# Cross-attention over keys less the last one, with the last quarter of the queries placed ahead of the first scores

**Trace summary.** How to read it: one execution, slowest core, us unless ns; L and a number is a source line. 1 busy time by engine, 2 the same in 40 slices (tenths; PEclk the granted TensorE clock), 3 DMA queues, 4 the chain that set the end, 5 groups by cost and what they waited for, 6 DMA issues and landing times.

```text
span 91.5 us, 1788 instructions; the slowest of 8 cores (89.4 to 91.5 us)
## 1 busy us (share of the span) xinstructions
PE 85.3 (93%) x643; PEld 73.7 (81%) x643; DVE 61.9 (68%) x148; ACT 59.6 (65%) x143; POOL 34.2 (37%) x37
## 2 busy tenths in 40 slices
PE   4999998999999999999999999978999999999980
PEld 1339888879999999999989786653798988999970
DVE  1263177399998797797855375785999962886750
ACT  5030054299597598988999994669999913836530
POOL 3000767319805599700000008899996000000000
PEclk9999999999999999999999999999999999999999
DMA  1989999999999854997100000000000000000001
GB/s 36 222 236 254 316 292 306 313 351 366 275 310 343 228 91 59 255 287 215 59 0 0 0 0 0 0 7 0 0 0 0 0 0 0 0 7 0 0 4 57
DMA packets 4376, 11.19 MB, mean 122 GB/s; under 512 B 496, under 2 KB 1552, under 8 KB 3856
## 3 DMA queue, kind: packets, MB, share of 16 engines
q1 hardware_dynamic: 4368, 11.08, 42.0%
HBM read 10.95 MB, written 0.13 MB: 121 GB/s over the span
## 4 chain that ended last, share of the span: by engine, by line
PE 77%; ACT 8%; DVE 7%; DMA 3%; issue 2%; DVEq 0%; ACTq 0%
PE ps L405 22%; PE ps L689 8%; PE ps L625 8%; PE ps L397 6%; PE ps L398 5%; PE ps L634 4%; PE ps L537 4%; PE ps L451 4%; PE ps L492 3%; DMA rows<-in_rows 3%; PE ps L715 2%; ACT qk_hi L742 2%; ACT ps L750 2%; ACT w L774 1%; PE ps L496 1%
## 5 line engine op out<-in xcount | busy, mean ns | idle before, releaser
L742 ACT CAST qk_hi<-ps 128x512 fp32r<-128x512 f32 x8 | 4.3, 589 | 10.5 <-PE ps L451 10.5
L750 ACT ACTIVATE ps<-ps,neg_max 128x257 f32<-128x257 f32 x16 | 7.4, 465 | 3.2 <-DVE neg_max L977 3.2
L1005 DVE SCALAR_TENSOR_TENSOR zT<-last_probs,rows,ps 128x256 f32<-128x256 f32 x16 | 7.0, 477 | 3.7 <-PE ps L405 3.7
L359 POOL TENSOR_SCALAR w<-w_raw,sign 128x2048 fp32r<-128x2048 f32 x1 | 2.0, 1967 | 16.9 <-DVE w_raw L1023 16.9
L314 POOL TENSOR_TENSOR ctx_lo<-ctx_raw,ctx_hi 128x512 fp32r<-128x512 f32 x4 | 5.1, 1278 | 8.0 <-ACT ctx_hi L780 8.0
L625 PE MATMUL ps<-driven,tri_b 128*128 128x256 f32 x32 | 7.5, 384 | 0.5 <-DVE driven L1093 0.5
L689 PE MATMUL ps<-h,w 128*128 128x256 f32 x64 | 7.8, 282 | 0.0
L689 PEld LDWEIGHTS ps<-h,w 128*128 128x128 f32 x64 | 7.7, 188 | 0.0
L625 PEld LDWEIGHTS ps<-driven,tri_b 128*128 128x128 f32 x32 | 5.8, 190 | 2.3 <-issue 1.7
L405 PE MATMUL ps<-ctxT_hi,qk_hi 128*128 128x258 f32 x32 | 7.3, 308 | 0.3 <-DVE qk_lo L970 0.3
L970 DVE TENSOR_TENSOR qk_lo<-ps,qk_hi 128x512 fp32r<-128x512 f32 x8 | 5.2, 685 | 3.0 <-ACT qk_hi L742 3.0
(11 more groups left out here) (154 smaller groups left out, 236.6 us busy)
## 6 DMA issues: line engine op xcount, KB each, us to landing
a_rows<-in_a_rows SPq DMA_DIRECT2D x1, 1536.0 KB, 13.6
ctxT_raw<-in_ctxT SPq DMA_DIRECT2D x4, 258.0 KB, 8.4
wq<-in_wq SPq DMA_DIRECT2D x4, 256.0 KB, 5.2
ctx_raw<-in_ctx SPq DMA_DIRECT2D x4, 256.0 KB, 10.6
wv<-in_wv SPq DMA_DIRECT2D x1, 1024.0 KB, 13.2
wo<-in_wo SPq DMA_DIRECT2D x1, 1024.0 KB, 15.7
k<-in_k SPq DMA_DIRECT2D x1, 1024.0 KB, 18.8
wkT<-in_wk SPq DMA_DIRECT2D x2, 256.0 KB, 6.0
```

The costliest lines, as they stand in the source:

```text
L742: act.copy(query_keys_place(qk_hi, i // 2, i % 2), query_keys_in_bank(i // 2, i % 2).rearrange("p c b j q -> p c (b j) q")) \
L750: last = act.activation(exps, exps, ACT.Exp, bias=neg_max[:, u % PB, gi:gi + 1], accum_out=row_sum[:, u % PB, gi:gi + 1])
L1005: last = dve.scalar_tensor_tensor(zT[:, c, half * H // 2:(half + 1) * H // 2, b * L:(b + 1) * L], last_probs[u % 2][:].rearrange("p (h q) ...
```

**Timings so far.**

| What | Value |
|---|---|
| Median of 3 runs | 93.29 us (92.32 to 93.36) |
| The profiled execution's own time | 93.31 us |
| Its span on the slowest core (core 7) | 91.5 us (89.4 to 91.5 over the cores) |
| TensorE busy | 85.3 us, 93% of the span |
| VectorE busy | 61.9 us, 68% |
| ScalarE busy | 59.6 us, 65% |
| GpSimd busy | 34.2 us, 37% |
| Chain that ended last | TensorE 77%, ScalarE 8%, VectorE 7%, DMA 3% |

**Computes.**

```python
# x: 32 x 32 x 256, ctx: 32 x 257 x 256, 16 heads of 64
q = (layernorm(x) @ Wq + bq)                       # per head
k, v = ctx @ Wk + bk, ctx @ Wv + bv
probs = softmax(einsum('bhqd,bhkd->bhqk', q, k) / sqrt(64), axis=-1)
z = einsum('bhqk,bhkd->bhqd', probs, v)
x = x + z @ Wo + bo
```

**Modification.**

- Context rows are taken less the last key's row (on GpSimd, after the last row has been loaded onto all 128 partitions, 128 KB for each sequence); the weighted context then is the sum over 256 keys plus the last row itself. The turned probabilities of the last key and their copies are gone. Banks of the weighted context now alternate between 6 and 7.
- The fourth group of queries stands ahead of the scores of unit 0, which are no longer cut by it; VectorE scales these queries ahead of the fourth low part of the query-keys.
- In the first norm, the copy of the turned x moves from ScalarE to VectorE, the clearing of the operand for keep-awake matmuls from VectorE to GpSimd, and the keep-awake matmuls are set otherwise.
- Three later tiles (wc, skip, x1c) share the memory of the loaded last rows.

```diff
+BEFORE_CONTEXT = {"ctxT2": 0, "ctxT3": 1, "ctx1": 2, "ctx2": 3}
...
             for dst, src in loads:
                 sync.dma_start(dst, ins[src]).then_inc(sig[f"{src}_in"], 16)
+                if src in BEFORE_CONTEXT:
+                    b = BEFORE_CONTEXT[src]
+                    sync.dma_start(last_rows[:, b], ins[f"last{b}"].partition_broadcast(P)).then_inc(sig[f"last{b}_in"], 16)
...
+            pool.memset(idle[:], 0.0).then_inc(sig["idle_set"], 1)
             pool.memset(eps[:, 0:1], EPS)
...
+            def by_key_difference(b):
+                pool.wait_ge(sig[f"ctx{b}_in"], 16)
+                pool.wait_ge(sig[f"last{b}_in"], 16)
+                pool.tensor_tensor(ctx_raw[:, b], ctx_raw[:, b], spread(last_rows[:, b], 1, KC), ALU.subtract) \
+                    .then_inc(sig["ctx_diff"], 1)
...
             for b in range(TB - 1):
                 by_channel(b)
+            by_key_difference(0)
             by_key_low(0)
+            by_key_difference(1)
             by_channel(TB - 1)
-            for b in range(1, TB):
+            by_key_low(1)
+            for b in range(2, TB):
+                by_key_difference(b)
                 by_key_low(b)
...
             keep_awake(WARM[0], 0)
+            keep_awake(1, 0, 2 * P)
...
             last.then_inc(sig["x_turned"], 1)
-            keep_awake(WARM[1], 0)
             pe.wait_ge(sig["var1_ready"], 1)
             pe.transpose(bank(7, P), mv[:, 0, 0:1].to_broadcast([P, P]), ident).then_inc(sig["mean1_turned"], 1)
-            keep_awake(WARM[2], 0, 2 * P)
+            keep_awake(WARM[1], 0)
             pe.wait_ge(sig["rstd1_ready"], 1)
             pe.transpose(bank(6, P), rstd[:, 0:1].to_broadcast([P, P]), ident).then_inc(sig["rstd1_turned"], 1)
-            keep_awake(WARM[3], 0)
+            keep_awake(WARM[2], 0)
+            keep_awake(WARM[3], 0, P)
...
-                for gi in range(2):
-                    last = pe.transpose(last_turned_place(u)[:, gi * P:(gi + 1) * P],
-                                        pr[:, gi, SK - 1:SK].to_broadcast([P, P]), ident)
-                last.then_inc(sig["last_turned"], 1)
...
             query_keys(1)
-            scores(0, [0])
             queries(3, 6, 2)
-            scores(0, [1])
+            scores(0)
             query_keys(2)
...
-            act.wait_ge(sig["x_turned"], 1)
-            act.copy(xT[:].rearrange("p c n -> p (c n)"), bank(5, D)).then_inc(sig["xT_ready"], 1)
             act.wait_ge(sig["eps_set"], 1)
             inverse_deviation(0)
...
-            def last_probabilities(u):
-                act.wait_ge(sig["last_turned"], u + 1)
-                if u >= 2:
-                    act.wait_ge(sig["zT_ready"], u - 1)
-                act.copy(last_probs[u % 2][:], last_turned_place(u)).then_inc(sig["last_ready"], 1)
...
             def by_key_high(b):
-                act.wait_ge(sig[f"ctx{b}_in"], 16)
+                act.wait_ge(sig["ctx_diff"], b + 1)
                 act.copy(ctx_hi[:, b], ctx_raw[:, b]).then_inc(sig["ctx_hi"], 1)
...
             statistics(0, x_in)
+            dve.wait_ge(sig["x_turned"], 1)
+            dve.tensor_copy(xT[:].rearrange("p c n -> p (c n)"), bank(5, D)).then_inc(sig["xT_ready"], 1)
...
-                    last = dve.scalar_tensor_tensor(
+                    last = dve.tensor_scalar(
                         zT[:, c, half * H // 2:(half + 1) * H // 2, b * L:(b + 1) * L],
-                        last_probs[u % 2][:].rearrange("p (h q) -> p h q", q=L),
-                        last_key[:, b * DC + c:b * DC + c + 1],
-                        bank(context_bank(u), 2 * P, c * 2 * P).rearrange("p (h q) -> p h q", q=L), ALU.mult, ALU.add)
+                        bank(context_bank(u), 2 * P, c * 2 * P).rearrange("p (h q) -> p h q", q=L),
+                        last_key[:, b * DC + c:b * DC + c + 1], None, ALU.add)
...
             query_keys_low(2)
+            queries(3, 6, 2)
             query_keys_low(3)
-            queries(3, 6, 2)
```

More of the change, by code:

```diff
@@ L41 @@
 CH = NS // NCH
-WARM = [5, 1, 1, 1, 3, 3]
+WARM = [5, 1, 1, 1, 3]
 EPS = 1e-5
@@ L57 @@
 eps_set ident_zero ident_set idle_set xb_ready a_ready a_rows_ready diag_ready wout_mean wout_c_ready bout_mean skip_ready wx_mean_ready wx_c_ready wx_turned wx_ready wc_summed wc_first wc_second
-ctxT_hi ctxT_lo ctx_hi ctx_lo
+ctxT_hi ctxT_lo ctx_diff ctx_hi ctx_lo last0_in last1_in last2_in last3_in
 x_turned xT_ready stats1_ready var1_ready ln1_ready rstd1_ready mean1_turned rstd1_turned xc1T_ready x1T_ready q_summed bq_ready q_ready qk_summed qk_hi qk_lo
-scores_ready max_ready exp_done inv_ready probs_ready p_turned last_turned pT_hi pT_lo last_ready z_summed zT_ready
+scores_ready max_ready exp_done inv_ready probs_ready p_turned pT_hi pT_lo z_summed zT_ready
 o_summed oT_ready attn_summed x1_ready stats2_ready var2_ready ln2_ready rstd2_ready shift2_ready xn2_ready xn2_in_psum x1b_ready
@@ L168, in perceiver_block @@
         pT_hi, pT_lo = turned[:2], turned[2:]
-        last_probs = [sb(f"last_probs{i}", [P, 2 * P]) for i in range(2)]
+        (last_rows,), in_last_rows = region("last_rows", TB * D, [("last_rows", [P, TB, D])])
         (zT,), in_zT = region("weighted_context", DC * H * P, [("zT", [P, DC, H, P])])
@@ L176, in perceiver_block @@
         a_rows, diag = in_ctx_raw([("a_rows", [P, 3, DC, NCH, P], F32), ("diag", [P, DC, NCH, P], F32)])
-        wc = sb("wc", [P, DC, D])
+        wc, skip, x1c = in_last_rows([("wc", [P, DC, D], F32), ("skip", [P, D], F32), ("x1c", [P, D], F32)])
         wout_c = sb("wout_c", [P, DC, D])
@@ L181, in perceiver_block @@
         bout_mean = sb("bout_mean", [P, 1])
-        skip = sb("skip", [P, D])
-        x1c = sb("x1c", [P, D])
         x1, x1b, xn2, sp, delta, rx1T, rT, tri_b = in_ctx(
@@ L215, in perceiver_block @@
         ps = stack.enter_context(nc.psum_tensor("ps", [P, 8, 512], F32))
-        Z, Z_END, LAST = 6, 3, 7
+        Z_BANK = [6, 7]
         X2T_BANK = [2, 3]
@@ L256, in context_bank @@
         def context_bank(u):
-            return Z_END if u == UNITS - 1 else Z
-        def last_turned_place(u):
-            return bank(LAST, 2 * P, (u % 2) * 2 * P) if u else bank(5, 2 * P, 2 * P)
+            return Z_BANK[u % 2]
         def bank(i, n=512, at=0):
@@ L483, in turn_probs @@
                 pe.wait_ge(sig["probs_ready"], u + 1)
-                if u <= 1:
-                    queries_left(6 + 2 * u)
+                if u == 0:
+                    queries_left(6)
                 if u >= 1:
                     pe.wait_ge(sig["pT_lo"], KC * u)
-                    pe.wait_ge(sig["last_ready"], u)
                 pr = probs[u % PB]
@@ L492, in turn_probs @@
                         last = pe.transpose(turned_place(u, k)[:, gi * P:(gi + 1) * P], pr[:, gi, k * P:(k + 1) * P], ident)
-                    if u or k == 0:
-                        last.then_inc(sig["p_turned"], 1)
-                for gi in range(2):
-                    last = pe.transpose(last_turned_place(u)[:, gi * P:(gi + 1) * P],
-                                        pr[:, gi, SK - 1:SK].to_broadcast([P, P]), ident)
-                last.then_inc(sig["last_turned"], 1)
+                    last.then_inc(sig["p_turned"], 1)
             def weighted_context(u):
                 b, half = unit(u)
-                if u == 0:
-                    queries_left(7)
+                if u <= 1:
+                    queries_left(7 + u)
                 if half == 0:
@@ L506, in weighted_context @@
                 pe.wait_ge(sig["pT_lo"], KC * (u + 1))
[L507 to L510, removed]
+                if u >= 2:
+                    pe.wait_ge(sig["zT_ready"], u - 1)
                 for c in range(DC):
@@ L758, in probs_high @@
                 for k in range(KC):
[L759 to L762, removed]
+                    act.wait_ge(sig["p_turned"], KC * u + k + 1)
                     act.copy(pT_hi[u % 2][:, k].rearrange("p g n -> p (g n)"), turned_place(u, k)) \
                         .then_inc(sig["pT_hi"], 1)
-            def last_probabilities(u):
-                act.wait_ge(sig["last_turned"], u + 1)
-                if u >= 2:
-                    act.wait_ge(sig["zT_ready"], u - 1)
-                act.copy(last_probs[u % 2][:], last_turned_place(u)).then_inc(sig["last_ready"], 1)
             def second_weights(c):
@@ L793, in _ @@
                     probs_high(0)
-                    last_probabilities(0)
                 exponentials(s, 0)
@@ L798, in _ @@
                 exponentials(s, 1)
-                if s > 1:
-                    last_probabilities(s - 1)
                 if s < TB:
@@ L810, in _ @@
             probs_high(UNITS - 1)
-            last_probabilities(UNITS - 1)
             act.wait_ge(sig["scores_ready"], UNITS)
@@ L927, in _ @@
         def _(dve):
-            dve.memset(idle[:], 0.0).then_inc(sig["idle_set"], 1)
             def statistics(i, rows):
@@ L985, in normalise @@
                 if u >= PB:
```

(14 more changed lines are left out.)

**Predicted.** TensorE was taken to bound the kernel where the change acts. 93.3 - 1.5 - 0.4 + 0.3 + 0.1 = 91.8 us, less 0.3 to 0.4 us for a possible sooner fast pace, gave 91.5 us, range 90.0 to 93.1 us.

**After the run.** Change in run time: +8.2%.

The changed kernel takes 101.33 us (100.42 to 102.29, 4 runs) against 93.33 us (92.32 to 93.91, 4 runs): slower, with a ratio of 1.082 (95% interval 1.076 to 1.088). The profiled execution was the longest of the four, 102.29 us, with a span of 100.1 us on core 7, the same core as in the profile before.

What follows compares the result with a forecast made beforehand.

Steps and rivals of the forecast that it cites:

- the term for what is added: Loop of units: four added differences on GpSimd, 5.1 us in all, cost 0.1 us as GpSimd has the room.
- The differences hold back the high and channel parts: Rival, loop: every step waits 0.5 us or more, 93.5 us; 95.3 us with all differences on the chain; no own chance.
- The rival's upper figure: Loop: the time if all four GpSimd differences fall on the chain, 95.3 us; no chance of its own.
- The two transposes of each unit, 1.5 us: Loop, TensorE: dropping the last key's transposes saves 0.22 us in each of eight units, 1.8 us, counted as 1.5 us.
- The norm, 0.4 us: First norm: ScalarE's 0.37 us copy, moved to VectorE, overlaps the inverse deviation, so about 0.4 us goes.
- the chance of a sooner fast pace, 1.7 us: Query matmuls: busier TensorE speeds up sooner, eight pairs save 1.7 us; chance about one in four, counted 0.3 to 0.4 us.
- The scaling of the fourth group of queries, moved ahead of the last low part: 0.3 us lost: Before the loop: this 0.41 us scaling makes the second half of unit 0's scores wait, losing about 0.3 us.

**Why the prediction was wrong.**

**The main cause: loads without a price.** The forecast was 91.5 us, in 90.0 to 93.1; the kernel took 101.33 us. The step that failed is the term for what is added: it priced four subtractions on GpSimd, at 0.1 us, and put the four loads of the last context rows at nothing, without a reason. Each is 128 KB, one 1 KB row read 128 times, and they stand early in the one queue of loads, ahead of everything not yet issued. With these loads alone added to the kernel before, the time went from 95.02 to 101.66 us (on the chip of the experiments); with the same bytes and packets read from 128 distinct rows, the changed kernel took 93.84 us there. The whole change cost 8.0 us on its own chip; what lies between that and the 6.6 us of the loads alone was not measured. In the stretch of 12 to 24 us the rate on the slowest core was 323 GB/s before, 147 GB/s changed, and 323 GB/s with distinct rows. The Trainium skill, HBM Reference, Specifications (TRN2), puts a core's share at about 358 GB/s; the 323 GB/s of the kernel before lie near it. So there was little room to catch up.

**How a late load became 8 us.** ScalarE works in order, and a conversion of the second layer's signs stands in front of the next unit's exponentials. In the changed kernel the load of these signs was issued at 24.67 us instead of 13.55 and landed at 41.8 us instead of about 32.4; ScalarE stood 8.07 us, TensorE 7.07 us. With that load moved ahead of the value weights, and nothing else, the changed kernel took 94.55 us, no longer slower than before (95.02 us). When TensorE came back after the stop, it was at a granted clock of 0.50, the 1.2 GHz level: twelve matmuls of the weighted context took 2.93 us (1.45 us at the usual pace), and the next step 3.8 us instead of 3.35: about 1.9 us more, by rows of that core. The Trainium skill, TensorE: Matmul & The Clock Gate, What's actually happening, has it that the throttled state is the default and activity releases it; this trace agrees (1.00 before the stop, 0.50 after, 1.00 again by about 49 us).

**"The differences hold back the high and channel parts", the rival of 93.5 to 95.3 us.** The direction was right, the mechanism a side matter: on the slowest core TensorE waited 1.77 us for a context by channel, on GpSimd behind a difference that had itself waited 1.43 us for its context load. With distinct rows the same wait was at most 0.2 us on any core, and with no differences at all the loads still cost 6.6 us. The rival's upper figure does not add up either: four differences of 1.28 us on top of 91.5 us give 96.6 us, not 95.3.

**The two transposes of each unit, 1.5 us.** Right: a step of the loop takes 3.35 us instead of 3.54, 0.19 us times eight. With the loads from distinct rows the whole change took 93.84 us, and the norm's part and the order of the queries alone took 95.39 us on the same chip: 1.55 us between them, with the handling of the last key, its loads among it, as the difference.

**The norm, 0.4 us, and the chance of a sooner fast pace, 1.7 us.** The copy of the turned x left ScalarE's path and the profiled core won about 0.3 us (2.71 us from the arrival of x to the first query before, 2.40 us after), and its fast pace (two query matmuls in 0.22 us instead of 0.43 us) came at 7.3 us instead of just after 10 us. So the sooner pace, given one chance in four, came; with the changed norm 31 of 32 profiled cores had it by 7.8 us, with the old one 10 of 16. But the forecast read one core's start as the kernel's, and the metric is the slowest core: with the norm's part and the order of the queries alone the kernel took 95.39 us against 95.02 us. That these parts gain anything in the metric is not shown.

**The scaling of the fourth group of queries, moved ahead of the last low part: 0.3 us lost.** Right in kind and near in size: the scores behind it waited 0.51 us, against 0.28 us in the same place before.

**What to carry to other kernels.**

Give every added load a term of its own: its bytes, its form, and what stands behind it in the queue. One row read by all partitions costs far more than its bytes; hold copies in HBM, as measured here, or put it behind all that a computation waits for, which was not tried. And ask of every engine that works in order which wait for a load stands in front of urgent work, as the conversion of the signs did: a trace without a wait there does not show how little is to spare.

**What the runs showed of the hardware.**

- With 128 packets of 1 KB from one HBM row, four times over, the transfers of a core ran at 147 to 271 GB/s from 12 to 24 us, against 320 to 326 before; with the same packets from distinct rows, at 311 to 323 GB/s. What in the memory or the DMA path does it stays open.
- The loss is uneven over the cores: with the loads alone ScalarE waited 0.4 us for the second layer's signs on core 0 and 7.3 us on core 4.
- SyncE's issue of a load, 0.4 to 0.8 us for the first loads of the kernel before, took up to 3.92 us there (a bias row read 128 times) and 3.70 us in the changed kernel (a context load behind the last of the four new ones). What SyncE has yet to issue waits behind such an issue.
- The granted clock reads 1.00 at the start of all these traces while two query matmuls take 0.43 us, and 0.22 us later: the pace at the start has to be read from the matmuls. The moment at which it doubles differed by over 3 us between cores of one execution, and core spans by 2 us with it.
